# Layer 1 of the other core's tiles computed with tokens on partitions, on VectorE

**Profile.** One profiled execution on the slowest core, in us unless ns is written; L12 is line 12 of the kernel. 1 busy time (PEld: TensorE's weight loads), 2 busy tenths in 40 slices (PEclk: granted clock), 3 DMA queues, 4 the chain that ended last, 5 costly groups with the idle time before them and its releaser, 6 DMA issues.

```text
span 372.6 us, 6132 instructions; the slowest of 8 cores (365.3 to 372.6 us)
## 1 busy us (share of the span) xinstructions
PE 295.3 (79%) x2228; PEld 223.0 (60%) x2228; DVE 222.2 (60%) x466; ACT 170.8 (46%) x322; POOL 116.8 (31%) x207
## 2 busy tenths in 40 slices
PE   1354690978297639999999999998988889898984
PEld 0353690968296629878887888955654344444353
DVE  4173380677269636475388598489675858676023
ACT  3051162475057415164554466324135647565760
POOL 4043144005433571447166663335350000000000
PEclk9995696698889857899999999999999989999996
DMA  8548898759886999305253436980006700000001
GB/s 154 103 90 179 141 111 192 174 100 117 200 159 143 153 203 213 69 6 141 73 124 114 113 106 193 184 270 30 0 0 125 149 2 4 0 2 0 2 2 56
DMA packets 81408, 39.09 MB, mean 105 GB/s; under 512 B 58037, under 2 KB 76090, under 8 KB 80994
## 3 DMA queue, kind: packets, MB, share of 16 engines
q1 hardware_dynamic: 78850, 34.99, 46.2%
q10 hardware_dynamic: 2304, 3.67, 4.1%
q0 software_dynamic: 224, 0.03, 0.1%
HBM read 29.32 MB, written 9.22 MB: 103 GB/s over the span
## 4 chain that ended last, share of the span: by engine, by line
PE 51%; DVE 14%; DMA 13%; issue 8%; SPq 6%; ACT 6%; POOL 1%; ACTq 1%; POOLq 0%
PE PS L1114 25%; DMA scr_qk<-piece 6%; PE PS L1313 5%; PE PS L1276 4%; PE PS L1300 4%; DVE nmp L903 3%; PE PS L1172 3%; DMA piece<-scr_qk 3%; DVE piece L733 2%; DMA piece<-scr_c 2%; SPq L524 2%; DMA piece<-in_b_o 2%; SPq L543 2%; PE PS L1191 2%; ACT piece L959 1%
## 5 line engine op out<-in xcount | busy, mean ns | idle before, releaser
L1114 PE MATMUL PS<-xb,piece 128*128 128x512 f32 (+1 forms) x336 | 81.0, 389 | 7.8 <-DVE xb L733 7.5
L903 DVE TENSOR_REDUCE nmp<-PS 128x1 f32<-128x512 f32 (+1 forms) x96 | 53.5, 596 | 27.6 <-PE PS L1279 25.1
L1114 PEld LDWEIGHTS PS<-xb,piece 128*128 128x128 f32 x336 | 59.3, 207 | 17.9 <-DVE xb L733 7.9
L1094 ACT ACTIVATE piece<-PS 128x1024 f32<-128x1024 f32 (+3 forms) x64 | 42.5, 706 | 19.6 <-PE PS L1303 11.1
L1114 PE MATMUL PS<-piece,piece 128*128 128x512 f32 (+1 forms) x216 | 44.9, 351 | 0.0
L1172 PE MATMUL PS<-piece,piece 104*128 104x128 bf16 x128 | 16.8, 296 | 31.6 <-DMA piece<-scr_qk 22.0
L832 DVE TENSOR_REDUCE nm<-PS 128x4 f32<-128x512 f32 x32 | 20.0, 684 | 34.6 <-PE PS L1172 34.6
L720 POOL TENSOR_TENSOR piece<-piece,piece 128x512 fp32r<-128x512 f32 x20 | 30.1, 1505 | 32.9 <-ACT piece L1060 32.9
L1114 PEld LDWEIGHTS PS<-piece,piece 128*128 128x128 f32 x216 | 34.3, 191 | 4.8
L1172 PEld LDWEIGHTS PS<-piece,piece 104*128 104x128 bf16 x128 | 14.0, 121 | 33.2 <-issue 24.8
L1276 PE MATMUL PS<-piece,piece 103*128 103x512 bf16 (+1 forms) x96 | 31.7, 356 | 1.7 <-DVE nmp L903 1.5
(11 more groups left out here) (150 smaller groups left out, 527.2 us busy)
## 6 DMA issues: line engine op xcount, KB each, us to landing
scr_qk<-piece SPq DMA_DIRECT2D x8, 384.0 KB, 7.0
piece<-scr_qk SPq DMA_DIRECT2D x16, 192.0 KB, 3.9
piece<-in_w_gate SPq DMA_DIRECT2D x10, 256.0 KB, 3.9
piece<-in_w_up SPq DMA_DIRECT2D x10, 256.0 KB, 4.3
piece<-in_w_down SPq DMA_DIRECT2D x10, 256.0 KB, 4.8
piece<-scr_qk SPq DMA_DIRECT2D x16, 128.0 KB, 4.1
piece<-scr_v SPq DMA_DIRECT2D x8, 256.0 KB, 3.9
piece<-scr_cmb ACTq DMA_DIRECT2D x8, 256.0 KB, 3.5
```

Of the source, the lines that this page charges most:

```text
L903: V.tensor_reduce(nmp[:, hh, i, part:part + 1], PS[:, BANK[event], 0:a_width(i, part)], AX.X, ALU.max).then_inc(s["a_maxed"], 1)
L1094: A.activation(PT[n % 2][:, 2 * p:2 * p + 2, 0:w], PS[:, 2 * p:2 * p + 2, 0:w], ACT.Exp, scale=SCALE).then_inc(s["p_ready"], 1)
L1114: last = M.matmul(to, left(a, k), right(z, k), start=start and n == 0, stop=stop and n + 1 == len(passes))
```

**Timings so far.**

- time, median of 3 runs: 373.65 us (372.87 to 374.4)
- the profiled execution's own time: 374.37 us
- span, slowest core: 372.6 us (cores: 365.3 to 372.6)
- TensorE busy: 295.3 us (79%), 2,228 matmuls
- VectorE busy: 222.2 us (60%), 466 instructions
- ScalarE busy: 170.8 us (46%)
- GpSimd busy: 116.8 us (31%)
- mean granted clock of TensorE, slowest core: 0.903
- HBM read, written: 29.32 MB, 9.22 MB

**Computes.**

```python
# layer 1 (x: 4 x 1024 x 256, 16 heads of 16)
xn = layernorm(x)
q, k, v = split((xn @ W_qkv + b_qkv).reshape(B, S, 16, 48), axis=-1)
scores = einsum('bshd,bsgd->bshg', q, k) / sqrt(16)      # 16 x 16 for each token
attn = softmax(scores, axis=-1)
context = einsum('bshg,bsgd->bshd', attn, v).reshape(B, S, 256)
gate = sigmoid(xn @ Wq.T @ routers.T)                    # 255 nodes of a tree of depth 8
ret = leaf_probabilities(gate) @ leaf_values             # 256 leaves
x = x + context @ W_out + b_out + ret @ Wout_w.T + Wout_b
# layer 2
xn = layernorm(x)
K, Q, V = split(xn @ W_kqv + b_kqv, 3)                   # causal attention over 1,024 tokens
y = softmax(where(causal, -inf, Q @ K.T) / sqrt(16)) @ V @ W_o + b_o
combine = top2(softmax(xn @ router_w))                   # 8 experts, 256 wide, and a shared one, 512 wide
x = x + y + sum_e combine_e * ((silu(xn @ gate_e) * (xn @ up_e)) @ down_e) + shared
```

**Patch.** Tiles 0 to 3 stay as they were, with chunks 0 and 1. For tiles 4 to 7 queries and keys are computed with tokens on partitions (`qkv1`, bias by a product with ones), and VectorE multiplies and sums: `dot0` makes, for four heads at a time, a product of 4 x 16 x 16 elements per token and reduces it over the last axis; `mix0` does the same with probabilities and values. A tile has 8 such products and 8 reductions. `soft0` takes the maxima and subtracts them, ScalarE takes the exponentials, `even0` divides by the sums, and `cturn0` transposes the context on TensorE; nothing of these tiles goes through DRAM. `project(4)` and the dot products of tile 4 come ahead of slot 0; 45% of the remaining events of tiles 4 to 7 are spread among the slots of the own tiles, the rest among the experts, keys and values. The second raw weights' and third expert weights' places hold buffers of the new path, so the high parts of experts 1 and 2 wait for tiles 4 and 5.

```diff
     def of(kind, j, quads=False):
-        if 0 <= j < TB:
+        if 0 <= j < OWN:
             order.extend([(kind, 0, Q4 * j + b) for b in range(Q4)] if quads else [(kind, 0, j)])
-
-    chunk = i // CH + (2 if i % CH else 1)
-    odd, even = ((i % CH == p) * (chunk < NCH) for p in (1, 0))
-    tiles, sides = range(CH * chunk, CH * (chunk + 1)), (2 * chunk, 2 * chunk + 1)
+    sides = (2, 3) if i == 0 else ()
     of("max0", i, True)
     of("norm1", i - 3)
     of("neg0", i)
     of("exp0", i - 1, True)
-    order += [("norm0", 0, j) for j in tiles] * odd
     of("ctx0", i - 2)
     of("leafT0", i - 1)
     of("llow0", i - 1)
-    order += [("qk0", 0, u) for u in sides] * even
+    order += [("qk0", 0, u) for u in sides]
     of("clow0", i - 2)
-    if i + 1 >= TB - CH:
-        of("stack0", i + 1)
     of("vg0", i + 1)
     of("turn1", i - 3)
-    order += [("turn0", 0, j) for j in tiles] * odd
     of("pv0", i - 1)
     of("cload0", i - 1)
-    order += [("split0", 0, u) for u in sides] * even + [("low0", 0, j) for j in tiles] * odd
+    order += [("split0", 0, u) for u in sides]
     of("low1", i - 3)
     of("out0", i - 2)
     of("add0", i - 2)
@@ -164,9 +160,29 @@
     of("stats1", i - 2)
     of("tree0", i + 1)
     of("vload0", i + 1)
-    if CH <= i + CH < TB - CH:
+    if i + CH < OWN:
         of("stack0", i + CH)
     return order
+
+
+def project(j):
+
+    return [(e, 0, j) for e in ("norm0", "turn0", "low0", "qkv1", "vg0", "tree0")]
+
+
+def dots(j):
+    return [("dot0", 0, Q4 * j + m) for m in range(Q4)]
+
+
+def by_token(j):
+
+    of = lambda *kinds: [(e, 0, j) for e in kinds]
+    more = j + 1 < TB
+    nxt, ahead = project(j + 1) if more else [], dots(j + 1) if more else []
+    mix = [("mix0", 0, Q4 * j + m) for m in range(Q4)]
+    order = of("soft0") + nxt[:2] + mix[:1] + nxt[2:4] + mix[1:2] + of("leafT0") + mix[2:3] + of("llow0") + nxt[4:] + mix[3:]
+    order += of("even0", "cturn0", "ctx0") + ahead[:1] + of("clow0", "out0") + ahead[1:2] + of("add0", "stats1") + ahead[2:3]
+    return order + of("norm1", "turn1") + ahead[3:] + of("low1")
...
+BY_TOKEN_FIRST, BY_TOKEN_ALONE = 5, 45
...
     alone += [("vg0", 0, 0), ("tree0", 0, 0), ("vload0", 0, 0), ("stats0", 0, 1)] + enter(range(CH, 2 * CH)) + low(range(CH, 2 * CH))
-    for i in range(OWN + 2):
-        alone += slot(i) + ([("wload0", 0, 0)], [], [("wload", 0, 0)], [("wload", 0, 1)], [], [])[i]
-        if i >= WW:
-            n = i - WW
-            alone += [("wload", 0, n + 1)] * (n > 0) + [("WH", 0, n), ("WL", 0, n)]
-    alone.insert(alone.index(("exp0", 0, Q4)), ("weights0", 0, 3))
-
-    rest = [e for i in range(OWN + 2, TB + 3) for event in slot(i)
-            for e in [event] + [None] * (3 if i > TB and event[0] in ("ctx0", "clow0", "add0", "norm1", "turn1") else 0)]
-    cut = rest.index(("low1", 0, OWN - 1)) + 7
-    alone += rest[:cut] + [("logits", 0, 0)]
-    beside = rest[cut:]
+    alone += project(OWN) + dots(OWN)
+
+    own = []
+    for i in range(OWN + 3):
+        own += slot(i) + ([("wload0", 0, 0)], [], [("wload", 0, 1)], [("wload", 0, 0)],
+                          [("WH", 0, 0), ("WL", 0, 0)], [("wload", 0, 2), ("WH", 0, 1), ("WL", 0, 1)],
+                          [("wload", 0, 3), ("WH", 0, 2), ("WL", 0, 2)])[i]
+    own.insert(own.index(("exp0", 0, Q4)), ("weights0", 0, 3))
+
+    tokens = [e for j in range(OWN, TB) for e in by_token(j)]
+    cut = len(tokens) * BY_TOKEN_ALONE // 100
+    first_slot = len(slot(0)) + 1
+    alone += spread(own[:first_slot], tokens[:BY_TOKEN_FIRST]) + spread(own[first_slot:], tokens[BY_TOKEN_FIRST:cut])
+    for j in range(TB):
+        if ("tree0", 0, j) in alone:
+            alone.remove(("tree0", 0, j))
+            alone.insert(alone.index(("vg0", 0, j)) + 1, ("tree0", 0, j))
+    alone.append(("logits", 0, 0))
     experts, end = expert_order(), 5
     lead = find_max(1)[:LEAD]
-    beside = spread(beside + keys_order() + find_max(0), experts[:-end]) + spread(lead, experts[-end:])
+    beside = spread(tokens[cut:] + keys_order() + find_max(0), experts[:-end]) + spread(lead, experts[-end:])
...
+        def products(eng, n, mix):
+
+            j, m = divmod(n, Q4)
+            i, heads = other(j), slice(Q4 * m, Q4 * m + Q4)
+            shape = [P, Q4, H, DK]
+            if mix:
+                a, b = S1[i][:, heads, :].unsqueeze(2).to_broadcast(shape), V1[i].unsqueeze(1).to_broadcast(shape)
+            else:
+                a, b = QK1[i][:, 0, heads, :].unsqueeze(2).to_broadcast(shape), QK1[i][:, 1, :, :].unsqueeze(1).to_broadcast(shape)
+            return eng.tensor_tensor(prod(j)[(0, 1, 0, 2)[m]], a, b, ALU.mult)
...
+                elif kind in ("dot0", "mix0"):
+
+                    j, m = divmod(n, Q4)
+                    i, mix = other(j), kind == "mix0"
+                    at = PIECES * i + Q4 * mix
+
+                    def multiply(piece):
+                        products(V, Q4 * j + piece, mix).then_inc(s["prod_ready"], 1)
+
+                    def add_up(piece):
+                        dve.wait_ge(s["prod_ready"], at + piece + 1)
+                        heads = slice(Q4 * piece, Q4 * piece + Q4)
+                        to = QK1[i][:, 0, heads, :] if mix else S1[i][:, heads, :]
+                        V.tensor_reduce(to, prod(j)[(0, 1, 0, 2)[piece]], AX.X, ALU.add).then_inc(s["summed"], 1)
+
+                    if m == 0:
+                        if mix:
+                            dve.wait_ge(s["probs_ready"], i + 1)
+                            dve.wait_ge(s["v0_ready"], nth("vg0", j) + 1)
+                            V.tensor_reduce(sum_s[:, i % 2, :], S1[i], AX.X, ALU.add).then_inc(s["sums_ready"], 1)
+                        else:
+                            dve.wait_ge(s["qk1_evac"], i + 1)
+                            if i == 0:
+                                dve.wait_ge(s["bias_ready"], 16)
+                            elif i == 2:
+                                dve.wait_ge(s["e0_scored"], Q4 * CH)
+                        multiply(0)
+                        multiply(1)
+                    elif m == 1:
+                        if mix:
+                            dve.wait_ge(s["sums_ready"], i + 1)
+                            step.did(V.reciprocal(sum_s[:, i % 2, :], sum_s[:, i % 2, :]))
+                        add_up(0)
+                        dve.wait_ge(s["summed"], at + 1)
+                        multiply(2)
+                    elif m == 2:
+                        multiply(3)
+                        add_up(1)
+                        add_up(2)
+                    else:
+                        add_up(3)
+                elif kind == "soft0":
+                    i = other(n)
+                    dve.wait_ge(s["summed"], PIECES * i + Q4)
+                    step.did(V.tensor_reduce(top_s[:, :], S1[i], AX.X, ALU.max))
+                    V.tensor_tensor(S1[i], S1[i], top_s[:, :].unsqueeze(2).to_broadcast([P, H, H]), ALU.subtract).then_inc(s["shift_ready"], 1)
+                elif kind == "even0":
+
+                    i = other(n)
+                    dve.wait_ge(s["summed"], PIECES * (i + 1))
+                    by_head = lambda a: a.rearrange("p (c b) d -> p c b d", c=KD)
+                    to = QK1[i][:, 1, :, :].rearrange("p h d -> p (h d)").rearrange("p (d b c) -> p c b d", b=H // KD, c=KD)
+                    V.tensor_tensor(to, by_head(QK1[i][:, 0, :, :]),
+                                    by_head(sum_s[:, i % 2, :].unsqueeze(2).to_broadcast([P, H, DK])), ALU.mult).then_inc(s["ctx_ready"], 1)
...
+                elif kind == "qkv1":
+                    i = other(n)
+                    act.wait_ge(s["qkv1_done"], i + 1)
+                    if i == 2:
+                        act.wait_ge(s["e0_scored"], Q4 * CH)
+                    A.copy(QK1[i].rearrange("p s (c b) d -> p (s c) b d", c=KD),
+                           PS[:, BANK[event], :].rearrange("p (a d b) -> p a b d", d=DK, b=H // KD)).then_inc(s["qk1_evac"], 1)
+                elif kind == "soft0":
+                    i = other(n)
+                    act.wait_ge(s["shift_ready"], i + 1)
+                    A.activation(S1[i], S1[i], ACT.Exp, scale=SCALE).then_inc(s["probs_ready"], 1)
...
+                        A.copy(V1[other(n)].rearrange("p d (c b) -> p d c b", c=KD),
+                               PS[:, BANK[event], 0:D].rearrange("p (b c d) -> p d c b", c=KD, d=DK)).then_inc(s["v0_ready"], 1)
...
-                    if n == WW - 1:
+                    if n == 1:
+                        act.wait_ge(s["ctxT0_done"], 2)
+                    elif n == WW - 1:
                         act.wait_ge(s["bias_ready"], 16)
+                        act.wait_ge(s["summed"], 2 * PIECES)
...
+                elif kind == "qkv1":
+                    pe.wait_ge(s["xlow_ready"], n + 1)
+                    if n == OWN:
+                        pe.wait_ge(s["bias_ready"], 16)
+                    bias(PS[:, BANK[event], :], BQK, 2 * D)
```

(117 more changed lines are left out.)

88 lines of the change are left out of this document (48 added, 40 removed), and 1 row of the table LAST_READ.

**Estimate beforehand.** It took the chain of transfers to pace the first part and nearly full VectorE and TensorE, waiting for each other, the second. With the attention unchanged, 373.65 - 24 + 12 gave about 362 us, range 350 to 377.

**After the run.** New time over old: 1.0892, so slower.

The changed kernel took 407.19 us (median of 4 runs, 404.98 to 408.24) against 373.53 us for the kernel before on the same chip. The ratio is 1.0892, 95% interval 1.084 to 1.0943: 34 us slower. The profiled execution took 406.83 us, its slowest core 404.7.

The account below looks back on a forecast made before the run.

Parts of the forecast that it names:

- The amount of work: VectorE, whole kernel: busy time goes from 222 to about 278 us, with 78 us for the 64 added operations.
- The failed step in the first part: Before the experts: own tiles no longer wait for chunks 2 and 3; end near 133 instead of 157, gain 24.
- The failed step in the second part: Experts' part: VectorE 122 us, TensorE about 112, each waiting for the other; about 135 us instead of 123, loss 12.
- TensorE's sum: Second part, with the experts: TensorE's busy time falls from 119 to about 112 us.
- The way to slower: VectorE holds up gating (second part loses 21), products hold up own tiles (first gains only 14): 381 us; slower 0.17.
- forecast 12 us net gain: Whole kernel: first part gains 24 us, second loses 12, attention keeps its 93; 373.65 us becomes about 362.

**Why the prediction was wrong.**

**The main cause.** The products and sums added for tiles 4 to 7 (the token tiles) take 83.6 us of VectorE, and they stand in its program order ahead of short operations that the own tiles (0 to 3) and the experts wait for. With all of them cut to a quarter of their width (33 us), and order, waits and buffers kept, cores took 362 to 370 us instead of 395 to 405. With two GpSimd trees shortened as well, the kernel took 376.1 us, 1.0014 times the one before (interval 0.9983 to 1.0045), where the whole change took 1.0892 times; the trees left the distance from the first to the last gating product of the experts, "gating span" below, where it was (132 us, and 131 without). The difference of the ratios, 0.088 of 373.5 us, is 33 us: nearly the whole loss of 34, for 50 us of VectorE. Being level with the kernel before is a balance: at a quarter of the products the part ahead of the experts ends at 137 us instead of 157, and the part with the experts takes 140 us instead of 123.

**The amount of work was right for VectorE.** The forecast was 278 us in all; it is 280. It put 95 us into the first part (from 22 us to the first gating product) and 122 into the second (from there to the second attention); they are 100 and 119. One product takes 1.22 us as taken from the 1,024-element subtraction; the 64 operations take 83.6 us instead of the 78 forecast, because some products were held up beside GpSimd (last section), and the rest of VectorE's work came out smaller.

**The failed step in the first part: "VectorE has some 95 us and fits in a shorter stretch", end near 133, a gain of 24.** It ended at 155, a gain of 2. The change did leave a shorter chain: with the products at a quarter the first expert's gating came at 137 us, 20 sooner than before. How much of that is the two chunks' transfers, for whose reloads TensorE had waited, no run isolates. The whole products took 18 of the 20 back. An average fill of 100 in 133 us looks like room, but the own tiles' low parts, reciprocals and maxima wait in program order behind 1.2 us operations, and TensorE waits for what VectorE makes: 44 us for normalised rows and 20 us for the token tiles' divided context over the whole kernel, where before it had waited 22 us for reloads and 7 us for normalised rows. With the products of tiles 4 and 5 alone cut to a quarter, the gating began at 139 to 143 us.

**The failed step in the second part: "takes about 135 us instead of 123".** It took 157. The forecast added up each engine over the part (122 and 112 us) and let them run nearly side by side. They are not full at the same time: up to the eleventh gating product VectorE is busy 67 of 82 us and TensorE 60, and after it TensorE 70 of 75 us and VectorE 53. All of the gating span's loss, 81 us instead of 52 for the first ten steps, lies where the token tiles stand among the experts. There TensorE is idle 22 of 82 us, some 18 of them waiting for the token tiles' normalised rows and divided context; before it was idle 1 of 52. Cutting the products of tiles 6 and 7 alone to a quarter brought the gating span from 140 to 146 us down to 128 to 131.

**TensorE's sum was wrong too.** 112 us was forecast for the second part; it is 130 (60.2 and 70.3), with 587 matmuls instead of 685. The 128-column products that left are the short ones. The largest group, 512 columns wide, stayed (226 before, 234 after) and took 444 ns each instead of 404: TensorE, which now waited in between, ran the first ten gating steps at a clock of 0.83 instead of 1.00. At a quarter of the products, with a clock of 0.94 over the part, it was still busy 123 us, so the clock is not all of the error.

**The way to slower was named, but too small.** It had VectorE hold up the gating and the own tiles, at 381 us with a chance of 0.17. Both things happened; the second part lost 34 instead of 21, the first gained 2 instead of 14.

**A second cost, located and not explained.** Even at a quarter of the products the gating span is 127 to 131 us against 116 before, and at a sixteenth, which leaves 24 us of VectorE, it is the same, though the kernel then took 0.9874 of the time before. So of the forecast 12 us net gain at most 5 would be left with the products that short. On the core with 131 us the added 15 us lie in the first ten gating steps: 67 us, of which TensorE is busy 55 at a clock of 0.91; before it was 52, with 51 busy at 1.00. So some 11 us are more idle time and some 4 us slower or wider matmuls. Shortening the GpSimd trees did not move them. That the idle time is the token tiles' steps (norm, transpose, projection, products, softmax, transpose, output) waiting for each other is what the waits suggest: TensorE waited 5.1 us there for the normalised rows and 4.3 us for the divided context, but it shows no wait for the expert weights that the change makes late, and VectorE waited 4.2 us for their high parts, against 6.0 before. No run isolates it. Moving 15% more of those events ahead of the experts cost 25 us before the experts and returned 10, cores 413 to 416 us, in a stretch where no engine was full. That shows that such a tile costs more than its 11 us of VectorE there; that the rest is its steps' latency is again not isolated.

**What to carry to other kernels.**

A gap in an engine's average fill is room only for work that does not stand in front of the operations others wait for; price added work at the place in the queue where it stands, and look at halves of a stage, not its sum. When two engines are near full in a stage, ask when each is, and expect the sum of the two phases, not the larger total. Before replacing transfers by computing, cut the computing to a small part with its order kept: here this showed that even products of a sixteenth of the width would have won little over 1%.

**What the runs showed of the hardware.**

A VectorE operation with two inputs in SBUF was held up for the length of the GpSimd work beside it. The timeline of the kernel after (start, us, engine):

```profile
143.63 7.82 POOL L801 TENSOR_TENSOR piece<-piece,piece 128x1536 fp32r<-128x1536 f32 x2 [1.90 <-ACT piece L1219]
...
144.20 8.34 DVE L571 TENSOR_TENSOR piece<-piece 128x1024 f32<-128x1024 f32 x2
```

And the same place with the products at a quarter:

```profile
127.16 7.01 POOL L802 TENSOR_TENSOR piece<-piece,piece 128x1536 fp32r<-128x1536 f32 x2 [1.20 <-ACT piece L1221]
...
128.00 6.46 DVE L572 TENSOR_TENSOR piece<-piece 128x256 f32<-128x256 f32 x2
```

Two products took 8.34 instead of 2.4 us, and two of a quarter of the width 6.46 us, so their time is the other engine's, not theirs. GpSimd lost too: its two operations, 3.4 us each when alone, took 7.82 and 7.01 us. The sums (`TENSOR_REDUCE`, one input) never left 1.20 to 1.22 us, also beside a GpSimd operation, which kept its time as well:

```profile
197.59 1.21 DVE L949 TENSOR_REDUCE piece<-piece 128x64 f32<-128x1024 f32 x1
197.75 1.28 POOL L813 TENSOR_TENSOR piece<-piece,piece 128x512 f32<-128x512 f32 x1 [0.78 <-DVE piece L1032]
```

The Trainium skill ("SBUF — State Buffer", "Who interferes with whom") states that a VectorE instruction with two SBUF inputs contends with a GpSimd instruction that reads SBUF, that the port pair they share is an exclusive lock, and that on this chip `tensor_reduce` never contends; the traces agree. Over the kernel it is at most some 7 us (45.6 us of products where 32 at 1.22 make 39).

Across the low stretches TensorE's granted clock was low where TensorE waited: 0.73 in the first part after the change, with 79 of 133 us busy, against 0.98 from the eleventh gating product on, with 70 of 75 us busy. Twelve 256-column matmuls took 2.6 us on the chain at 136 us, with 0.62 granted in 134 to 140 us, most of it at the lower level of 1.2 GHz, after TensorE had been busy 3.7 of the 12 us from 122 to 134. Twelve of the same width took 1.45 us at 182.5 us, with 1.00 (2.4 GHz) granted, after it had been busy all of the 12 us from 170 on.
